# A selective-scan decoder layer on one core: state steps of two states each instead of one

**Profiler page.** The page is one execution under the profiler, slowest core; times in us unless marked ns, Lnnn a source line. Parts: engine busy times, 40 slices in busy tenths (PEclk is TensorE's granted clock), DMA queues, the critical chain, the costliest instruction groups (busy, mean ns, idle before and its releaser), DMA issues. The chain is left out here.

```text
span 1407.3 us, 19356 instructions
## 1 busy us (share of the span) xinstructions
PE 1142.4 (81%) x5959; PEld 773.0 (55%) x5959; DVE 1244.7 (88%) x1697; ACT 984.3 (70%) x2209; POOL 941.3 (67%) x819
## 2 busy tenths in 40 slices
PE   4476789888887988889788888978788897878887
PEld 2244455655565565556556555655655565555554
DVE  2899999899999989999999999999999999999731
ACT  5566758777776877876787787678778767877432
POOL 0466657677786767777676777767677776768643
PEclk7677889899999989998999999899999989999998
DMA  7233333353434334343433434343343434335022
GB/s 198 98 121 128 113 130 130 122 164 138 143 139 141 132 127 157 136 144 122 158 128 137 150 137 144 122 158 131 135 150 137 143 126 156 128 129 174 23 60 76
DMA packets 77159, 185.91 MB, mean 132 GB/s; under 512 B 15848, under 2 KB 43904, under 8 KB 60672
## 3 DMA queue, kind: packets, MB, share of 16 engines
q1 hardware_dynamic: 77056, 184.68, 38.1%
HBM read 178.88 MB, written 5.77 MB: 131 GB/s over the span
## 5 line engine op out<-in xcount | busy, mean ns | idle before, releaser
L807 POOL TENSOR_TENSOR read<-state,bc_all 128x512 f32<-128x512 f32 x512 | 650.5, 1272 | 370.5 <-DVE state L756 305.3
L756 DVE TENSOR_TENSOR_SCAN state<-decay,drive_bank 128x512 f32<-128x512 f32 x512 | 622.5, 1216 | 36.5 <-ACT decay L600 5.8
L241 PE MATMUL y_bank<-ident,read 128*128 128x128 f32 x2048 | 334.6, 292 | 141.7 <-POOL read L807 140.5
L600 ACT ACTIVATE decay<-delta,a_neg 128x252 f32<-128x252 f32 x1024 | 422.8, 494 | 0.7
L241 PEld LDWEIGHTS y_bank<-ident,read 128*128 128x128 f32 x2048 | 258.5, 151 | 256.1 <-POOL read L807 199.6
L639 DVE TENSOR_TENSOR drive_bank<-dx_bank,bc_all 128x512 f32<-128x512 f32 x512 | 357.0, 697 | 34.7 <-DMA bc_all<-bc_dram 14.7
L836 POOL TENSOR_TENSOR hid<-gu,comb_all 128x512 f32<-128x512 f32 x128 | 162.4, 1270 | 30.5 <-DVE gu L772 14.0
L578 ACT ACTIVATE silu<-bank 128x512 f32<-128x512 f32 x144 | 86.0, 597 | 116.9 <-PE bank L237 104.8
L237 PE MATMUL bank<-x2T,up_w 128*128 128x512 f32 x256 | 139.0, 625 | 29.7 <-DVE gu L772 15.3
L237 PE MATMUL down_bank<-down_w,hid 128*128 128x128 f32 x1024 | 147.3, 291 | 10.8 <-POOL hid L836 9.4
L237 PEld LDWEIGHTS down_bank<-down_w,hid 128*128 128x128 f32 x1024 | 134.2, 203 | 27.0 <-POOL hid L836 18.9
(11 more groups left out here) (123 smaller groups left out, 1498.6 us busy)
## 6 DMA issues: line engine op xcount, KB each, us to landing
bc_all<-bc_dram SPq DMA_DIRECT2D x128, 1024.0 KB, 4.7
comb_all<-comb_dram SPq DMA_DIRECT2D x256, 128.0 KB, 3.1
x_in<-in_x_dram SPq DMA_DIRECT2D x16, 256.0 KB, 5.2
ctx_in<-in_ctx_dram SPq DMA_DIRECT2D x16, 256.0 KB, 5.4
out_dram<-y_out SPq DMA_DIRECT2D x16, 256.0 KB, 2.3
bc_dram<-proj SPq DMA_DIRECT2D x16, 64.0 KB, 2.3
gate_w<-in_L_ffn_gate_proj_dram SPq DMA_DIRECT2D x1, 512.0 KB, 4.7
up_w<-in_L_ffn_up_proj_dram SPq DMA_DIRECT2D x1, 512.0 KB, 6.5
```

The lines of the kernel that those rows point to most:

```text
L241: return e.matmul(out, in_, identity[0:n, 0:n], is_transpose=True, start=start, stop=stop, skip_group_check=True)
L600: done = e.activation(seqs(decay_t[j % DECAYS][:, h, :])[:, :, 1:T], seqs(delta[c % 2][:, h, sub * SUB:(sub + 1) * SUB])[:, :, 1:T], ACT.E ...
L756: e.tensor_tensor_scan(flat(state_t[k % STATE_BUFS][:, :, :]), flat(decay_t[k % DECAYS][:, :, :]), flat(drive_bank[:, :, :]), 0.0, ALU.mul ...
L807: e.tensor_tensor(read_t[k % READS][:, :, :], state_t[k % STATE_BUFS][:, :, :], bc_all[group % BC_BUFS][:, 1, k % GROUP, :].unsqueeze(1).t ...
```

**Old kernel.**

| | before |
|---|---|
| median of three runs | 1406.72 us |
| the profiled execution, its span | 1409.34 us, 1407.3 us |
| VectorE busy | 1244.7 us (88%) |
| TensorE busy | 1142.4 us (81%) |
| ScalarE busy | 984.3 us (70%) |
| GpSimd busy | 941.3 us (67%) |
| scan, VectorE, 512 instructions | 622.5 us, 1216 ns each |
| drive, VectorE, 512 instructions | 357.0 us, 697 ns each |
| read, GpSimd, 512 instructions | 650.5 us, 1272 ns each |
| decay, ScalarE, 1024 instructions | 422.8 us, 494 ns each |

**Task.**

```python
delta = softplus(delta_raw @ W_dt + b_dt)
A_bar = exp(delta[..., None] * A)                      # "decay": 16 states x 256 channels
Bx = delta[..., None] * B_in[:, :, None, :] * xc[..., None]   # "drive" = (delta * xc) * B; dx = delta * xc
def step(h, ins):
    a_t, bx_t, c_t, xc_t = ins
    h = a_t * h + bx_t                                 # the scan over 64 tokens
    y_t = einsum('bds,bs->bd', h, c_t) + D_param * xc_t   # "read" = h * C, then a sum over the states
    return (h, y_t)
x = layernorm(x + ssm(x)); x = layernorm(x + retention(x, ctx)); x = layernorm(x + experts(x))
```

**Modification.** A state step now holds two states (PAIR = 2). The scan, the drive and the read each take 1024 columns and there are 256 of each instead of 512. The drive takes two PSUM banks; dx has one bank instead of two, so that the copy for the next sub-chunk has to wait for the last drive of the one before. The decays keep their size of instruction (four in a step instead of two), in 7 buffers of two states each. States and reads have 2 buffers of two states instead of 3 of one. A slot is still the time of one state: drives stand at even slots, scans and reads at odd ones, the sum over states at every other slot. Most of the other work is moved by one to six slots (loads of x and of the context by more); the moves of that kind are cut below.

```diff
+PAIR = 2
+SUB_STEPS = STATES // PAIR
-DECAYS, STATE_BUFS, READS, BC_BUFS, COMBS = 14, 3, 3, 3, 3
+DECAYS, STATE_BUFS, READS, BC_BUFS, COMBS = 7, 2, 2, 3, 3
-        dx_banks = [ctx.enter_context(nc.psum_tensor(f"dx_bank{i}", [P, HALVES, SUB], F32)) for i in range(2)]
-        drive_bank = ctx.enter_context(nc.psum_tensor("drive_bank", [P, HALVES, SUB], F32))
+        dx_bank = ctx.enter_context(nc.psum_tensor("dx_bank", [P, HALVES, SUB], F32))
+        drive_bank = ctx.enter_context(nc.psum_tensor("drive_bank", [P, PAIR, HALVES, SUB], F32))
...
-        FFN_AT = [70, 71, 73, 74, 77, 84, 85, 86, 87]
+        EXP_AT = [11, 28]
+        EXP_SLOTS = 7
+        FFN_AT = [70, 72, 73, 74, 78, 84, 86, 87, 90]
...
 # ScalarE: dx into PSUM
-                    if (c := chunk_at(slot, -3 + STATES * sub)) is not None:
+                    if (c := chunk_at(slot, -2 + PER // 2 * sub)) is not None:
                         w.wait_ge(S["dx"], at(c, sub, SUBS))
-                        w.wait_ge(S["drive"], PER * (c - 1) + STATES * (sub + 1))
-                        copy(dx_banks[sub][:, :, :], dx[sub][:, :, :]).then_inc(S["dx_bank"], 1)
+                        w.wait_ge(S["drive"], CHUNK_STEPS * c + SUB_STEPS * sub)
+                        copy(dx_bank[:, :, :], dx[sub][:, :, :]).then_inc(S["dx_bank"], 1)
...
 # ScalarE: decays
                     w.wait_ge(S["state"], j - DECAYS + 1)
-                    for h in range(HALVES):
+                    for i in range(PAIR):
+                        for h in range(HALVES):
...
 # VectorE: drive
-                if 0 <= k < STEPS:
+                if k % 2 == 0 and 0 <= (j := k // 2) < STEPS:
...
-                    e.tensor_tensor(drive_bank[:, :, :], dx_banks[sub][:, :, :],
-                                    bc_all[group % BC_BUFS][:, 0, k % GROUP, :].unsqueeze(1).to_broadcast(
-                                        [P, HALVES, SUB]), ALU.mult).then_inc(S["drive"], 1)
+                    shape = [P, PAIR, HALVES, SUB]
+                    e.tensor_tensor(drive_bank[:, :, :, :], dx_bank[:, :, :].unsqueeze(1).to_broadcast(shape),
+                                    bc_all[group % BC_BUFS][:, 0, PAIR * i:PAIR * (i + 1), :].unsqueeze(2).to_broadcast(
+                                        shape), ALU.mult).then_inc(S["drive"], 1)
...
 # VectorE: scan
-                if 0 <= k < STEPS:
-                    w.wait_ge(S["decay"], k + 1)
-                    w.wait_ge(S["drive"], k + 1)
-                    w.wait_ge(S["read"], k - STATE_BUFS + 1)
-                    e.tensor_tensor_scan(flat(state_t[k % STATE_BUFS][:, :, :]), flat(decay_t[k % DECAYS][:, :, :]),
-                                         flat(drive_bank[:, :, :]), 0.0, ALU.mult, ALU.add).then_inc(
-                                             S["state"], 1)
+                if k % 2 == 1 and 0 <= (j := k // 2) < STEPS:
+                    w.wait_ge(S["decay"], j + 1)
+                    w.wait_ge(S["drive"], j + 1)
+                    w.wait_ge(S["read"], j - STATE_BUFS + 1)
+                    e.tensor_tensor_scan(flat(state_t[j % STATE_BUFS][:, :, :, :]), flat(decay_t[j % DECAYS][:, :, :, :]),
+                                         flat(drive_bank[:, :, :, :]), 0.0, ALU.mult, ALU.add).then_inc(S["state"], 1)
...
 # GpSimd: read
-                    w.wait_ge(S["y"], k - READS + 1)
-                    e.tensor_tensor(read_t[k % READS][:, :, :], state_t[k % STATE_BUFS][:, :, :],
+                    w.wait_ge(S["y"], j - READS + 1)
+                    e.tensor_tensor(read_t[j % READS][:, :, :, :], state_t[j % STATE_BUFS][:, :, :, :],
...
 # TensorE: sum over the states
-                if 0 <= (j := k - 2) < STEPS:
+                if (k - SUM_AT) % 2 == 0 and 0 <= (j := (k - SUM_AT) // 2) < STEPS:   # SUM_AT = 3
```

More of the change, by code:

```diff
@@ L193, in flat @@
         def flat(ap):
-            return ap.rearrange("p h n -> p (h n)")
+            return ap.rearrange("p i h n -> p (i h n)")
         FIRST, LAST = -24, (CHUNKS - 1) * PER + 99
@@ L202, in chunk_at @@
             return c if n == 0 and 0 <= c < CHUNKS else None
-        FFN_AT = [70, 71, 73, 74, 77, 84, 85, 86, 87]
+        EXP_AT = [11, 28]
+        EXP_SLOTS = 7
+        FFN_AT = [70, 72, 73, 74, 78, 84, 86, 87, 90]
         def decays_at(slot):
[L209 to L219, removed]
+            for at_slot, first in zip(EXP_AT, (SUB_STEPS - 1, 2 * SUB_STEPS - 1)):
+                c, n = divmod(slot - at_slot, PER)
+                if n < EXP_SLOTS:
+                    steps = range(first + SUB_STEPS * n // EXP_SLOTS, first + SUB_STEPS * (n + 1) // EXP_SLOTS)
+                    return [j for r in steps if 0 <= (j := c * CHUNK_STEPS + r) < STEPS]
+            return []
+        SUM_AT = 3
         block = ctx.enter_context(nc.Block())
@@ L245, in _ @@
                 k = slot
-                if (c := chunk_at(slot, -23)) is not None:
+                if (c := chunk_at(slot, -24)) is not None:
                     if c == 0:
@@ L255, in _ @@
                     bank.free = (S["xT"], at(c))
-                for h, where in enumerate((-22, -20)):
+                for h, where in enumerate((-22, -19)):
                     if (c := chunk_at(slot, where)) is not None:
@@ L261, in _ @@
                         bank.free = (S["conv_tap"], at(c, 3 * h + 2, 6))
-                if (c := chunk_at(slot, -13)) is not None:
+                if (c := chunk_at(slot, -16)) is not None:
                     bank = take(("proj", c), slot, 1.5)
@@ L277, in _ @@
                         bank.free = (S["delta"], at(c, h, 2))
-                for sub, where in enumerate((6, 25)):
+                for sub, where in enumerate((5, 26)):
                     if (c := chunk_at(slot, where)) is not None:
@@ L301, in _ @@
                     bank.free = (S["flip_copy"], 3)
-                if (c := chunk_at(slot, 28)) is not None:
+                if (c := chunk_at(slot, 30)) is not None:
                     bank = take(("ctxT", c), slot, 1)
@@ L316, in _ @@
                         bank.free = (S["k_rot"], at(c, i, 2))
-                if (c := chunk_at(slot, 31)) is not None:
+                if (c := chunk_at(slot, 33)) is not None:
                     bank = take(("v", c), slot, 1)
@@ L347, in _ @@
                     bank.free = (NORMED[LN1], at(c))
-                if (c := chunk_at(slot, 45)) is not None:
+                if (c := chunk_at(slot, 43)) is not None:
                     bank = take(("x1T", c), slot, 1)
@@ L362, in _ @@
                         bank.free = (S["q_rot"], at(c, i, 2))
-                if (c := chunk_at(slot, 51)) is not None:
+                if (c := chunk_at(slot, 52)) is not None:
                     bank = take(("score", c), slot, 1.5)
@@ L382, in _ @@
                     bank.free = (NORMED[LN2], at(c))
-                if (c := chunk_at(slot, 56)) is not None:
+                if (c := chunk_at(slot, 59)) is not None:
                     bank = take(("x2T", c), slot, 1)
@@ L398, in _ @@
                     bank.free = (S["router"], at(c, 0, ROUTER))
-                if (c := chunk_at(slot, 68)) is not None:
+                if (c := chunk_at(slot, 69)) is not None:
                     bank = take(("combT", c), slot, 1)
@@ L405, in _ @@
                     bank.free = (S["combT"], at(c))
-                if 0 <= (j := k - 2) < STEPS:
-                    c, r = divmod(j, PER)
-                    sub, n = divmod(r, STATES)
+                if (k - SUM_AT) % 2 == 0 and 0 <= (j := (k - SUM_AT) // 2) < STEPS:
+                    c, r = divmod(j, CHUNK_STEPS)
+                    sub, n = divmod(r, SUB_STEPS)
                     if n == 0:
@@ L418, in _ @@
                     w.wait_ge(S["read"], j + 1)
-                    for q in range(SUB_BLOCKS):
-                        for h in range(HALVES):
-                            done = flip(y_bank[:, q, h * P:(h + 1) * P], read_t[j % READS][:, h, q * P:(q + 1) * P],
-                                        start=False, stop=n == STATES - 1)
+                    for i in range(PAIR):
+                        for q in range(SUB_BLOCKS):
+                            for h in range(HALVES):
+                                done = flip(y_bank[:, q, h * P:(h + 1) * P],
+                                            read_t[j % READS][:, i, h, q * P:(q + 1) * P], start=False,
+                                            stop=i == PAIR - 1 and n == SUB_STEPS - 1)
                     done.then_inc(S["y"], 1)
@@ L482, in _ @@
                     copy(xT[c % 3][:, :], bank_of["xT", c][:, :]).then_inc(S["xT"], 1)
-                for h, where in enumerate((-22, -19)):
+                for h, where in enumerate((-22, -18)):
                     if (c := chunk_at(slot, where)) is not None:
@@ L489, in _ @@
                                          S["conv_bias"], 1)
-                if (c := chunk_at(slot, -12)) is not None:
+                if (c := chunk_at(slot, -15)) is not None:
```

(80 more changed lines are left out.)

30 lines of the change are left out of this document (16 added, 14 removed).

**Outcome.** The kernel now needs 7.6% less time.

The changed kernel takes 1300.55 us, the median of four runs (1297.38 to 1300.87), beside 1407.94 us (1404.1 to 1409.27) for the kernel before: a ratio of 0.9236, with a 95% interval of 0.9212 to 0.9261, or 107 us less. The profiled execution took 1300.71 us, with a span of 1298.7 us.

What follows compares the result with a forecast made beforehand. The prediction took VectorE to bound the kernel where the change acts. From 1406.7 us it subtracted 100 us for VectorE's saving and added 18 us given back, about 1325 us, with a range of 1290 to 1370 us.

Steps and rivals of the forecast that it cites:

- VectorE bounds the middle of the kernel: In a stretch of one chunk VectorE is busy 77.62 of 81.40 us, so time taken from it shortens the chunk.
- Size of what VectorE saves, about 100 us: VectorE's drives and scans: 0.44 us saved per pair, 0.33 where gaps are filled; some 0.39 us times 256, or 100 us.
- The change takes away starts, not columns: On VectorE each start costs about 0.15 us and each column 1.05 ns; wider drives and scans save only starts.
- I give back about 18 us: VectorE's use per chunk nears TensorE's 68.27 us, so waits of TensorE for its three banks return to VectorE: about 18 us.
- ScalarE late at the single dx bank, the way to a slower kernel: ScalarE behind at the dx copy, 3.8 us twice a chunk, eats the 6.2 us saved and adds 1.4: about 1430 us.

**Why the prediction came out as it did.**

**VectorE bounds the middle of the kernel: right.** The span fell by 108.6 us; VectorE's busy time fell by 69.8 us and the gaps ahead of its drives and scans by 27.0 us, 96.8 us together. Adding 35.5 us of busy time to GpSimd, by cutting its read (the product with C) in two, cost 4 us.

**Size of what VectorE saves, about 100 us: right.** A wide drive was expected at 1.23 us and took 1.230; a wide scan was expected at 2.28 us and took 2.283; the step of two states, from one drive to the next, was expected at 3.65 us and took 3.65. Over all pairs, some of them with other work in the gaps, 0.39 us per pair was expected, and 96.8 us over 256 pairs is 0.378 us.

**"The change takes away starts, not columns": the size was right, the cause was not.** The main cause of the measured gain is that VectorE waits for its own last result twice per pair of states in place of four times. A row of instructions that each wait for the one ahead is called a chain below. With as many drives and scans as before, cut in halves and put in the order drive, drive, scan, scan so that none needs the one just ahead, the kernel took 1289.4 us, less than the changed kernel's 1300.55. With the same instructions in the same order, but each waiting for the one ahead of it, it took 1423.6 us. So the waits of the chain are worth 134 us between these two. The wide instructions, each waiting for the one ahead, are worth 123 us against the narrow ones that do so too, with all else the same. What part of that is starts is an estimate from the steps: a second 512 columns add 0.54 us to a drive (1.33 against 0.79 us from its start to the next) and 1.07 us to a scan (2.32 against 1.25 us), 3.22 us for the columns of two states. The chained single steps of before take 4.08 us, 0.86 more over four instructions, or 0.21 us each; the two wide ones take 3.65 us, 0.43 more, again 0.21 each; the four unchained halves take 3.42 us, 0.05 each. By this a start costs 0.05 us, and waiting for the last result another 0.16 us. Of the 0.43 us that a pair saves, 0.33 are then the two waits and 0.10 the two starts, some 26 us over 256 pairs. The prediction took the fixed part of an instruction's duration, about 0.15 us, for the price of a start. Where the next instruction needn't wait it starts some 0.1 us before that duration is over (two drives of 0.69 us take 1.27 us together). The size came out all the same because wide instructions halve starts and waits together.

The Trainium skill, VectorE: DVE Perf Modes, section "The DRAIN you can't avoid", says of eight copies that a semaphore after each cost nothing extra. Every drive and scan signals in all of these kernels, so no run here shows that. The Trainium skill, VectorE: DVE Perf Modes, section "Rules for kernel authors", advises for chained Vector instructions to "Minimize op *count*, not sems". The runs differ from that: the kernel with 512 more VectorE instructions was the faster one (1289.4 against 1300.55 us), and at one number of instructions and of waits, what the waits ask for moved the time from 1289.4 to 1423.6 us. The measurement decides.

**"I give back about 18 us": this term failed.** It stood for TensorE's waits coming back to VectorE and for the single dx bank. Instead the rest of VectorE's idle time fell by 11.8 us. VectorE waited 4.4 us longer for TensorE ahead of the experts' product (30.6 against 26.2 us), but 7.6 us less at the router's scores (3.4 against 11.0) and 5.8 us less for decays (none against 5.8). TensorE came less close to the limit than the prediction had it, with 68.27 us in a chunk beside VectorE's 71.5: it was busy 64.4 us of 75, with a granted clock of 1.00, and VectorE 72.9. Stretches of 81.4 us of the kernel before show TensorE busy for 67.8 to 70.6 us at 0.92 to 0.98. With -11.8 in place of +18 the sum gives 1406.7 - 96.8 - 11.8 = 1298 us, and 1300.55 were measured. The forecast of 1325 us was 24 us too high: this term was 30 us too high, and the rest of the sum some 5 us too low.

**ScalarE late at the single dx bank, the way to a slower kernel: it didn't happen.** In the changed kernel ScalarE waits for VectorE's last drive (18.3 us in all, 29 times), and VectorE never waits for the copy; the scan of 2.28 us covers it.

```profile
ACT dx_bank L465 <- DVE drive_bank L644: 18.3, 29, 1.6
```

In another layout the copy may well be a danger: with VectorE's steps single again and the one bank kept, ScalarE waited 120.1 us at that copy and the kernel took 1518.8 us. How much of that time is the copy's doing wasn't separated.

**What the prediction left out: the moved slots.** It priced none of them. They are the places, counted in slots of one state step, at which the other work of the layer stands in each engine's order. With that work back at its old slots the kernel took 1444.4 us, 2.6% slower than before the change, though VectorE's busy time was nearly the same (1187.7 against 1174.9 us). One item among them, the context's transpose and its copy ahead of the burst of decays, is worth 38 us by itself (1338.6 us), 27.8 of them in VectorE's waits for decays. So the shorter chain is what pays, and the moved slots are what keeps other engines from taking it back. No run shows that they earn anything by themselves: with everything as changed, but VectorE's drives and scans narrow and chained, the kernel took 1423.6 us, 1.0% more than before. The moved slots weren't tried in the kernel before. Which other items carry the rest of the 144 us stays open.

**What to carry to other kernels.**

Look in the timeline for pairs of instructions on the limiting engine where the second waits for the first, and compare the distance between their starts with that of two independent neighbours of the same shape. Where they differ, make the chain shorter: wider instructions do it, and reordering two independent items so that each waits for an older result did it a little better here (3.42 against 3.65 us per step, 1289.4 against 1300.55 us for the kernel) without changing the number of instructions. Then place the other engines' work again: with the step twice as coarse the old slots cost 144 us, and the first place to look is whatever an in-order engine must wait for just ahead of a burst that the limiting engine needs.

**What the runs showed of the hardware.**

An instruction of VectorE that waits for the one before it starts 0.79 us after a drive of 0.70 us and 1.25 us after a scan of 1.22 us; one that doesn't starts before the other's end, so that two drives take 1.27 us together (1.43 us when chained) and two scans 2.32 us (2.48 us when chained). So VectorE's busy time itself holds part of the price of a chain: 1254.9 us with the four halves chained and 1177.9 us without, for the same 1697 instructions.

The scan takes 1.07 us for 512 further columns and the drive 0.54 us. The Trainium skill, DVE: opcode table, instruction layouts, handler registers and perf-mode slots, section "6. Datapath and trigger behaviour", says that the built-in scan runs at half throughput; by these two numbers the trace agrees.

TensorE's granted clock differed between kernels with nearly the same busy share, and was mostly lower in the slower ones: 0.962 over the span at 82% busy in the changed kernel, 0.917 at 81% before, 0.905 at 80% with the four chained halves and 0.870 at 80% with the old slots. The order isn't strict: the fastest kernel, with the four unchained halves, had 0.951 at 84%. In the kernel before (windows view, same columns as above) the clock was 0.50, TensorE's 1.2 GHz level, from 904 to 908 us, after 8 us in which TensorE was busy for 7.28:

```profile
896.00:900.00 4.00, 4.00 (x16) 2.07 (x16) 3.82 (x5) 2.26 (x8) 3.52 (x5) 1.00 0.04 8
900.00:904.00 4.00, 3.28 (x7) 0.92 (x6) 3.70 (x6) 2.58 (x4) 3.67 (x4) 0.97 0.25 82
904.00:908.00 4.00, 4.00 (x14) 2.50 (x13) 3.75 (x5) 2.00 (x4) 1.89 (x3) 0.50 0.64 262
```

Such stretches, with the waits that follow them, may be part of what slower versions pay. No run held the clock apart from the rest, so that isn't shown.
